# Second attention: both 16-bit parts of the turned maxima on VectorE instead of one on ScalarE and one on VectorE

### What is the reference?

```python
q = q * cos + _rotate_half(q) * sin
k = k * cos + _rotate_half(k) * sin
scores = jnp.einsum('bhqd,bhkd->bhqk', q, k) / norm
scores = jnp.where(causal, scores, mask_value)
attn = jax.nn.softmax(scores, axis=-1)
out = jnp.einsum('bhqk,bhkd->bhqd', attn, v)
```

### What does the change do?

VectorE takes the high part as well, directly ahead of the low part, in the place in its list where it took the low part. ScalarE's eight high parts are gone. The same waits guard the buffer, and the transfers and the other engines are left as they were.

```diff
-                def max_hi(q):
-                    act.wait_ge(s["b_max_t_ready"], q + 1)
-                    if q >= 2:
-                        act.wait_ge(s[f"b_max_in{q % 2}"], 32 * (q // 2))
-                    nc.scalar.activation(mxh[:, q % 2, 0, :], max_bank(q)[0:2 * QT, 0:P], ACT.Copy,
-                                         scale=2.0 ** -MAX_EXP).then_inc(s["b_max_hi"], 1)
...
                 for n in range(2, NH):
-                    if n % 2 == 0 and n // 2 + 1 < NH // 2:
-                        max_hi(n // 2 + 1)
                     probabilities(n)
                     probabilities_hi(n)
...
-                def max_lo(q):
-                    dve.wait_ge(s["b_max_hi"], q + 1)
+                def max_parts(q):
+                    dve.wait_ge(s["b_max_t_ready"], q + 1)
                     if q >= 2:
                         dve.wait_ge(s[f"b_max_in{q % 2}"], 32 * (q // 2))
+                    nc.vector.tensor_scalar(mxh[:, q % 2, 0, :], max_bank(q)[0:2 * QT, 0:P], 2.0 ** -MAX_EXP, None,
+                                            ALU.mult).then_inc(s["b_max_hi"], 1)
+                    dve.wait_ge(s["b_max_hi"], q + 1)
                     nc.vector.scalar_tensor_tensor(mxh[:, q % 2, 1, :], max_bank(q)[0:2 * QT, 0:P], 2.0 ** -MAX_EXP,
                                                    mxh[:, q % 2, 0, :], ALU.mult, ALU.subtract
                                                    ).then_inc(s["b_max_lo"], 1)
...
                 for n in range(2, NH - 2):
                     if n % 2 == 0:
-                        max_lo(n // 2 + 1)
+                        max_parts(n // 2 + 1)
                     if n + AHEAD < NH:
                         maxima(n + AHEAD)
```

More of the change, by code:

```diff
@@ L1399, in scalar @@
                     nc.scalar.copy(dst, pick_bank(which, n)[0:4 * HD]).then_inc(s["b_picked_out"], 1)
-                max_hi(0)
                 parts_hi(3)
@@ L1415, in scalar @@
                 probabilities(0)
-                max_hi(1)
                 probabilities_hi(0)
@@ L1696, in vector @@
                 maxima(1)
-                max_lo(0)
+                max_parts(0)
                 dve.wait_ge(s["b_qk_projected"], 8)
@@ L1704, in vector @@
                 values_out(range(2))
-                max_lo(1)
+                max_parts(1)
                 maxima(5)
```

### What did one profiled run look like?

How to read it: one execution, slowest core, us unless ns; L and a number is a source line. 1 busy time by engine, 2 the same in 40 slices (tenths; PEclk the granted TensorE clock), 3 DMA queues, 4 the chain that set the end, 5 groups by cost and what they waited for, 6 DMA issues and landing times.

```text
span 237.8 us, 4242 instructions; the slowest of 8 cores (235.8 to 237.8 us)
## 1 busy us (share of the span) xinstructions
PE 208.6 (88%) x1642; PEld 149.1 (63%) x1642; DVE 163.1 (69%) x396; ACT 96.8 (41%) x162; POOL 35.2 (15%) x40
## 2 busy tenths in 40 slices
PE   7999899984075999998999999997999859999994
PEld 2499899864022865544556574745677643888883
DVE  3579999989929677887856368877876675334242
ACT  1463031235102344354553523261699980332330
POOL 3100000003002000000000001303598961000000
PEclk9999999999657999999999999999999955999999
DMA  6680015445763300000000000013600000000001
GB/s 122 190 281 15 1 33 66 105 122 145 142 89 115 149 4 0 0 0 3 0 1 3 0 0 10 9 49 96 150 1 6 3 1 3 0 0 3 0 3 44
DMA packets 17690, 11.67 MB, mean 49 GB/s; under 512 B 9587, under 2 KB 15235, under 8 KB 17667
## 3 DMA queue, kind: packets, MB, share of 16 engines
q1 hardware_dynamic: 17094, 11.08, 18.2%
q10 hardware_dynamic: 576, 0.32, 0.4%
HBM read 9.81 MB, written 1.57 MB: 48 GB/s over the span
## 4 chain that ended last, share of the span: by engine, by line
PE 43%; DVE 28%; DMA 9%; issue 9%; ACT 8%; SPq 1%; POOL 0%; ACTq 0%; DVEq 0%
PE banks L1059 17%; PE banks L1085 8%; DVE arena L470 8%; PE banks L1444 4%; PE banks L284 3%; DMA bd<-in_a_qkv_blocks 3%; DVE arena L1175 2%; DMA scratch<-arena 2%; ACT arena L1016 2%; PE banks L1532 2%; DMA xna<-scratch 2%; PE banks L1509 2%; ACT arena L1406 2%; ACT arena L1009 1%; DVE arena L447 1%
## 5 line engine op out<-in xcount | busy, mean ns | idle before, releaser
L1059 PE MATMUL banks<-row_memory,w_hi 128*128 128x256 f16 (+1 forms) x280 | 57.7, 315 | 0.3 <-ACT row_memory L1000 0.2
L1158 DVE TENSOR_TENSOR arena<-arena 128x512 f16<-128x512 f32 x24 | 16.6, 691 | 35.4 <-ACT arena L1016 35.4
L284 PE MATMUL banks<-w_hi 128*128 128x512 f16 x80 | 27.2, 488 | 12.1 <-DVE w_lo L424 10.7
L1085 PE MATMUL banks<-w_hi,arena 128*128 128x256 f16 x192 | 35.0, 273 | 2.3 <-ACT arena L1016 2.1
L1059 PEld LDWEIGHTS banks<-row_memory,w_hi 128*128 128x128 f16 x280 | 27.4, 99 | 14.0 <-ACT row_memory L1000 1.7
L1059 PE MATMUL banks<-row_memory,w_lo 128*128 128x256 f16 (+1 forms) x140 | 32.8, 316 | 0.0
L1009 ACT ACTIVATE arena<-banks,c_ge 128x512 f32<-128x512 f32 x24 | 16.4, 682 | 31.1 <-PE banks L1059 31.1
L707 PE MATMUL banks<-arena,con 128*128 128x128 f32 x200 | 24.2, 277 | 0.4 <-DVE arena L447 0.4
L1085 PEld LDWEIGHTS banks<-w_hi,arena 128*128 128x128 f16 x192 | 18.7, 98 | 9.3 <-ACT arena L1016 5.5
L284 PEld LDWEIGHTS banks<-w_hi 128*128 128x128 f16 x80 | 9.1, 117 | 24.4 <-DVE w_lo L424 10.9
L707 PEld LDWEIGHTS banks<-arena,con 128*128 128x128 f32 x200 | 23.1, 192 | 0.8 <-DVE arena L447 0.6
(11 more groups left out here) (185 smaller groups left out, 319.5 us busy)
## 6 DMA issues: line engine op xcount, KB each, us to landing
arena<-split_scales SPq DMA_DIRECT2D x12, 256.0 KB
arena<-in_b_qkv_t SPq DMA_DIRECT2D x1, 1280.0 KB, 7.1
row_memory<-in_x SPq DMA_DIRECT2D x4, 128.0 KB, 3.3
con<-in_consts SPq DMA_DIRECT2D x1, 512.0 KB, 8.8
row_memory<-in_x_rows SPq DMA_DIRECT2D x1, 512.0 KB, 8.1
scratch<-arena SPq DMA_DIRECT2D x4, 128.0 KB, 5.2
xna<-scratch SPq DMA_DIRECT2D x4, 128.0 KB
arena<-spill SPq DMA_DIRECT2D x2, 256.0 KB, 3.8
```

The source lines that it names most:

```text
L284: nc.tensor.matmul(o, w_hi[0][:, F - P:F], w_hi[0][:, F - ROWS:F], start=True, stop=True)
L1059: ins = nc.tensor.matmul(o[:, g * rows:(g + 1) * rows][:, cols], w[:, c:c + P], xx[:, kt, cols], start=n == 0, stop=n == 3 * KT - 1)
L1085: ins = nc.tensor.matmul(down_tile(j), v[i % R][:, g * rows + j * P:g * rows + (j + 1) * P], w[:, c:c + D], start=False, stop=end and v is ...
L1158: nc.vector.tensor_tensor(il[i % R], inter[i % R], ih[i % R], ALU.subtract).then_inc(s["inter_lo_ready"], 1)
```

### What were the times without the change?

| what | value |
|---|---|
| median of 3 runs | 244.65 us (241.84 to 260.46) |
| profiled execution, its own time | 239.65 us |
| its span on the slowest core | 237.8 us |
| busy: TensorE / VectorE / ScalarE / GpSimd | 88% / 69% / 41% / 15% |
| 172 to 185 us: TensorE / VectorE / ScalarE / GpSimd busy | 12.42 / 9.17 / 11.57 / 11.54 us of 13 |
| the 8 high parts on ScalarE (L1388) | median 261 ns each |
| the 8 low parts on VectorE (L1676) | median 279 ns each |

### Did it help?

The kernel now needs 1.2% more time.

The kernel takes 245.75 us (median of 15 runs, 242.91 to 247.42) against 244.24 us of the kernel before, run beside it: a ratio of 1.0118, with a 95% interval of 1.007 to 1.0165. (Executions fall into a faster and a slower state; the ratios here compare the faster ones, the medians take in all.) It is a little slower, clear of the noise, where a little faster had been forecast.

The account below looks back on a forecast made before the run. The second attention was taken as a ring per head pair, held by ScalarE, TensorE and transfers. About 0.35 us at the last pair plus hundredths elsewhere gave 0.3 to 0.6 us off; the forecast was 243.3 us, 240 to 246.

Parts of the forecast that it names:

- the 0.26 us per pair taken from ScalarE: Second attention, ScalarE: looks worth 8 x 0.26 = 2.1 us, but far less expected, as TensorE and transfers hold the same steps.
- in most pairs the high part would start no earlier: Pairs before the last: VectorE leaves its reductions at 178.47 us, ScalarE took the high part at 178.49, a tie.
- the last pair's parts would come sooner: Last pair: high part and both transfers about 0.7 us sooner; about 0.35 us of TensorE's 0.54 us wait can be had.
- the sum is 0.3 to 0.6 us off: Whole kernel: about 0.35 us at the last pair plus some hundredths at each other pair, 0.2% of the time.
- The way in which the time was said to end slower: Five pairs in the ring: VectorE reaches the turned maxima 0.3 us later, putting transfers and scores back 1.5 us, to 246.
- the ring: Second attention, per pair of heads: TensorE scores, ScalarE exponential and cast, VectorE maxima of later heads, two small transfers back.

### Why the prediction went the wrong way

The main cause of the slowdown is not in the work that was moved but in where the engines' instruction code is loaded. Taking 14 instructions out of ScalarE's list (8 operations and 6 waits) and putting 8 into VectorE's brought the two engines' 8 KB code loads, 10 us apart before, to the same spot, on top of the small transfer that carries the low part of the seventh pair's maxima. It landed 2.63 to 3.39 us after its issue instead of 1.55 to 1.59; TensorE stood 1.80 us before head 12 on the slowest core, and the step from the exponential of head 11 to that of head 12 went from 1.54 to 3.03 us on the mean of the eight cores. With 14 idle-time instructions added to ScalarE and 8 to VectorE, and the changed operations left as they are, the step was 1.57 us and the time 0.9971 of before (0.9896 to 1.0045). The kernel before, with no operation moved but a code load pushed to that spot, lost 0.86 us in the same step.

Point by point:

- That the 0.26 us per pair taken from ScalarE would bring little, because TensorE and the transfers hold the same steps: right. Of the steps from head 4 to head 11 five stayed at 1.38 or 1.59 us and one fell from 2.09 to 2.02. Another fell from 1.77 to 1.59, but not through this: it was 1.59 us too in the kernel before with its loads pushed elsewhere, because ScalarE's code load had stood on the sixth pair's transfer and left it.
- That in most pairs the high part would start no earlier, with VectorE coming out of its reductions at the same time: right, and the new operation took 0.27 us, for which the low part's 0.28 had stood.
- That the last pair's parts would come sooner, by about 0.35 us at the scores: the mechanism was right. TensorE had stood 0.54 to 0.58 us for that pair's transfers before head 14; after the change it stood there for no transfer on any core. With the code loads out of the way the step from head 13 to head 14 fell from 1.83 to 1.38 us. Not all of the 0.45 us is the transfers': on the two cores where TensorE's clock before the change fell only at the step's end or later it had been 1.75 us, which leaves 0.37. In the changed kernel itself that step was 1.73 us, with the clock at its lower level for most of it; the next step, wholly at that level, took 1.72.
- That the sum is 0.3 to 0.6 us off: this is the step that failed. It took each transfer's time as fixed, so it needed only the time at which a transfer is issued. The transfer of the seventh pair was issued as planned, 0.64 us behind the exponential of head 10 on every core, where it had been 0.36 to 0.64, and took 3.23 us where such a transfer had taken 1.55. Nothing in the sum asked what a shorter and a longer instruction list do to the loads of code.
- That the kernel would take 243.3 us: this does not follow from that sum, which taken off the 244.65 us of the runs before gives 244.0 to 244.4. No reason was given for the other 0.75 to 1.05 us.
- The way in which the time was said to end slower, VectorE reaching the maxima later than ScalarE did, did not happen either. The 246 us given for it lie close to the 245.75 measured, but for another reason.

Beside the step at head 12 the ring (heads 2 to 15) shows 0.41 us more at head 4, where some cores wait for the spilled heads. The runs did not separate a cause from scatter there. The last three steps also came at a lower clock than they could have. On core 1, from 192.88 to 198.05 us of the changed kernel:

```profile
192.88:198.05 5.17, 3.76 (x67) 3.23 (x63) 3.07 (x8) 4.29 (x7) 2.39 (x3) 0.58 0.00 0
```

and the same three steps on the same core with both code loads moved (stretch, its length, busy us of TensorE, its weight loads, VectorE, ScalarE, GpSimd, then the granted clock):

```profile
187.65:191.79 4.14, 3.15 (x60) 2.37 (x60) 3.93 (x9) 4.02 (x6) 3.68 (x4) 0.99 0.00 1
```

The three steps take 5.17 us at a mean granted clock of 0.58, most of it at the lower level of 1.2 GHz, and 4.14 us at 0.99. In the first case TensorE had just stood idle for 1.80 us; in the second it had not. But on this core the kernel before had no wait in this ring beyond 0.54 us, and its clock fell within these steps too:

```profile
188.23:193.13 4.90, 3.46 (x60) 2.69 (x60) 4.46 (x11) 4.18 (x7) 3.86 (x5) 0.78 0.00 0
```

So what made it fall is not shown. On the mean of the eight cores the three steps are 4.97 us in the changed kernel, 4.31 with both loads moved and 4.91 before the change, so this is a gain not collected rather than a part of the loss.

### What carries over to other kernels?

Adding or removing a few instructions moves the places at which each later block of an engine's code is loaded; where a stage hangs on small transfers issued just in time, look in the DMA queues for instruction loads beside the late one before blaming the edited operations. It can be tested with a handful of waits on a semaphore already raised, put into idle time of that engine: if the loss moves with them, it is the code. And a step limited by a 1.55 us transfer of 1 KB needs more lead than its quiet time: one load of code beside it made it 2.1 to 2.9 us, two 2.6 to 3.4.

### What was not expected of the hardware?

- A code load of 8,192 bytes, 0.3 to 0.6 us long itself, held back one of the four packets of a 1 KB transfer and put its landing off by 0.5 to 1.3 us when it began 0.9 to 1.5 us behind the issue. Two such loads held back two packets. The late packet started when the load ended, in 47 of 48 cases, and landed 0.6 to 1.7 us later, where 0.3 is usual. In the kernels where a small load began 0.2 to 0.7 us ahead of the issue, it held back none. Nor did one that began 1.51 to 1.79 us behind the issue of the fifth pair's low part, in the three kernels with ScalarE's load moved back; all four packets had started by then. In the changed kernel, with two loads, one that began at 1.57 us still did, so the recorded start alone does not decide it. The 16,384-byte load, 0.9 to 1.4 us long, began 1.1 to 1.7 us behind the issue in every core of the kernel before, in four of them ahead of the packets, and held back none by itself. Which of the 16 DMA engines carried what, the runs do not show.
- The Trainium skill, on its page "Runtime: NRT & Kernel Launch", section "Instruction fetch mechanics", says that each sequencer fetches its code through a DMA queue of its own in blocks of 16 KiB, and that crossing a block boundary is mostly hidden. The trace has blocks of 16,384 bytes on one queue and of 8,192 on another, among the latter those that moved when instructions were added to ScalarE's or VectorE's list. Here the cost was not in the engine whose code was loaded but in a transfer for which TensorE waited, 1.49 us at one step.
- An instruction that waits for two semaphores, both raised long before, took ScalarE 0.08 us: 116 of them lasted from 145.75 to 154.88 us.
